# The one-hots of src made by ScalarE instead of VectorE in a graph network kernel

**Profile.** One profiled execution on the slowest core, in us unless ns is written; L12 is line 12 of the kernel. 1 busy time (PEld: TensorE's weight loads), 2 busy tenths in 40 slices (PEclk: granted clock), 3 DMA queues, 4 the chain that ended last, 5 costly groups with the idle time before them and its releaser, 6 DMA issues. The chain is left out here.

```text
span 15601.1 us, 192376 instructions
## 1 busy us (share of the span) xinstructions
PE 9810.6 (63%) x69155; PEld 7617.3 (49%) x69156; DVE 6006.3 (38%) x9944; ACT 1954.9 (13%) x3786; POOL 7435.0 (48%) x7503
## 2 busy tenths in 40 slices
PE   5666666666666666666666666855555545555557
PEld 2555555555554455555555455633333333444445
DVE  2333333344445333333334444233333333333334
ACT  0000000000000000000000000143333333233332
POOL 2455554444432544555544442156666666555552
PEclk8787878877777778887778777566767666777776
DMA  2000000000001000000000000011111111111110
GB/s 31 18 18 18 18 18 18 17 15 15 15 15 21 16 16 16 17 17 17 17 14 14 15 14 19 19 41 42 42 42 42 42 42 41 36 34 34 34 36 19
DMA packets 455178, 380.53 MB, mean 24 GB/s; under 512 B 279005, under 2 KB 353213, under 8 KB 454838
## 3 DMA queue, kind: packets, MB, share of 16 engines
q0 software_dynamic: 236000, 172.50, 6.8%
q1 hardware_dynamic: 217470, 202.74, 4.6%
q10 hardware_dynamic: 1384, 0.18, 0.0%
HBM read 364.68 MB, written 10.21 MB: 24 GB/s over the span
## 5 line engine op out<-in xcount | busy, mean ns | idle before, releaser
L662 PE MATMUL banks<-work,store 128*128 128x224 bf16 x42000 | 5382.9, 282 | 2768.9 <-issue 2746.7
L662 PEld LDWEIGHTS banks<-work,store 128*128 128x128 bf16 x42000 | 4187.1, 105 | 3642.4 <-issue 3269.8
L864 POOL DMA_INDIRECT big<-hn_table,src_i x3125 | 3046.5, 975 | 2431.5 <-PEq L923 1361.1
L637 POOL DMA_INDIRECT big<-p_table,src_i x2125 | 2159.0, 1016 | 2471.2 <-PEq L682 1816.6
L637 POOL DMA_INDIRECT big<-h_table,src_i x2125 | 2159.5, 1016 | 2436.3 <-PEq L682 1816.2
L736 DVE SCALAR_TENSOR_TENSOR hot<-dst_f,win_base,banks 128x1536 bf16<-128x1536 f32 (+1 forms) x934 | 1741.7, 1894 | 2996.0 <-PE banks L679 2932.7
L920 PE MATMUL banks<-hot,big 128*64 128x128 f32 x8550 | 1468.0, 330 | 1715.6 <-issue 1654.9
L920 PEld LDWEIGHTS banks<-hot,big 128*64 128x64 f32 x8550 | 1262.1, 171 | 1990.0 <-issue 1975.0
L1018 DVE SCALAR_TENSOR_TENSOR hot<-dst_f,win_base,banks 128x1664 f32<-128x1664 f32 (+1 forms) x467 | 875.4, 1897 | 3113.2 <-remote 2911.4
L716 DVE TENSOR_REDUCE picked<-banks 128x64 f32<-128x896 f32 x500 | 542.3, 1085 | 2582.4 <-remote 2299.2
L707 DVE TENSOR_SCALAR store<-store,node_key 128x512 bf16<-128x512 f16 x3500 | 1012.7, 357 | 9.0 <-DMA store<-sel_dram 9.0
(11 more groups left out here) (178 smaller groups left out, 4900.4 us busy)
## 6 DMA issues: line engine op xcount, KB each, us to landing
shared<-in_edge SPq DMA_DIRECT2D x125, 800.0 KB
store<-sel_dram SPq DMA_DIRECT2D x250, 256.0 KB
big<-hn_table,src_i POOLq DMA_INDIRECT x3125
big<-p_table,src_i POOLq DMA_INDIRECT x2125
big<-h_table,src_i POOLq DMA_INDIRECT x2125
store<-sel_dram SPq DMA_DIRECT2D x250, 28.0 KB
store<-in_x SPq DMA_DIRECT2D x10, 625.0 KB
src_i<-in_src SPq DMA_DIRECT2D x375, 12.5 KB
```

Source lines behind the costliest of these rows:

```text
L637: pool.indirect_dma_start(buf[u][:, j, 0:ROW0], None, table, bass.IndirectOffsetOnAxis(ap=src_i[u][:, j:j + 1], axis=0),).then_inc(gathere ...
L662: pe.matmul(o, low_hot[gr][:, h, e], table0[:, h:HI1 * HI2:HI2, part:part + H], start=(h == 0 and part == HI), stop=False)
L864: pool.indirect_dma_start(buf[u][:, j, 0:F], None, table, bass.IndirectOffsetOnAxis(ap=src_i[u][:, j:j + 1], axis=0),).then_inc(gathered[u ...
```

**Timings so far.**

| | before |
|---|---|
| median of 3 runs (lowest to highest) | 15604.64 us (15596.02 to 15605.51) |
| profiled execution, its span | 15602.82 us, 15601.1 us |
| TensorE matmuls busy | 9810.6 us (63%) |
| VectorE busy | 6006.3 us (38%) |
| ScalarE busy | 1954.9 us (13%) |
| GpSimd busy | 7435.0 us (48%) |

**Task.**

```python
def mean_aggregate(x, src, dst, num_nodes):
    msgs = x[src]
    summed = jax.ops.segment_sum(msgs, dst, num_segments=num_nodes)
    deg = jax.ops.segment_sum(jnp.ones((src.shape[0],), x.dtype), dst, num_segments=num_nodes)
    return summed / jnp.maximum(deg, 1.0)[:, None]

h = x @ W_lin + b_lin
h = jnp.tanh(mean_aggregate(h, src, dst, N) @ W1_agg + h @ W1_root + b1)
out = jnp.tanh(mean_aggregate(h, src, dst, N) @ W2_agg + h @ W2_root + b2)
x = layernorm(x + out)
# second layer: m = h[src] * ssp(ssp(edge @ We1.T + be1) @ We2.T + be2), then segment_sum by dst
```

**Patch.** ScalarE makes both kinds of one-hot of src in two steps: the distance of a digit from the partition's key, by Abs with a negative key as bias, into scratch that lies in the unused half of the dst one-hots' buffers; then Relu of 1 minus the distance, which is 1 where they are equal and 0 elsewhere. The seven key rows of a group go in three portions (3, 3 and 1 rows), each distance instruction covering one row and each Relu one portion. The first portion's distances come ahead of the wait for the buffer. VectorE's comparisons are gone; its other work keeps its order, and TensorE's, GpSimd's and SyncE's programs are as before.

```diff
-        node_key = sb("node_key", [P, HI2])
+        node_off = sb("node_off", [P, HI2])
...
+        OFFS = ((0, 3), (3, 6), (6, 7))
+        key_off = [hot[k % 2][:, :, :].rearrange("p j w -> p (j w)").bitcast(F16)[:, (13 - k % 2) * WIN:(13 - k % 2) * WIN + (b - a) * GE]
+                   .rearrange("p (h e) -> p h e", h=b - a) for k, (a, b) in enumerate(OFFS)]
+        hi_off = hot[0][0:HI1, :, :].rearrange("p j w -> p (j w)").bitcast(F16)[:, 13 * WIN + GE:13 * WIN + 2 * GE]
...
-                pool.iota(node_key_i[:, :], pattern=[[P, HI2]], base=0, channel_multiplier=1)
+                pool.iota(node_off_i[:, :], pattern=[[-P, HI2]], base=0, channel_multiplier=-1)
...
+                @block.scalar
+                def _(act):
+                    def low_hots(gr, n, turn, u):
+                        es = slice(gr * GE, (gr + 1) * GE)
+                        if gr == 0:
+                            act.wait_ge(keys_in[u], 32 * turn)
+                        act.sem_inc(waited, 1)
+                        for k, (a, b) in enumerate(OFFS):
+                            act.drain()
+                            for h in range(a, b):
+                                act.activation(key_off[k][:, h - a, :], key_in[u][:, es], ACT.Abs,
+                                               bias=node_off[:, h:h + 1])
+                            if b == HI2:
+                                act.activation(hi_off, hi_in[u][:, es], ACT.Abs, bias=node_off[0:HI1, 0:1])
+                            act.drain()
+                            if k == 0 and (not isinstance(n, int) or n > 0):
+                                act.wait_ge(pick_psum[gr], n)
+                            act.activation(low_hot[gr][:, a:b, :], key_off[k], ACT.Relu, bias=1.0, scale=-1.0)
+                        act.activation(hi_hot[gr], hi_off, ACT.Relu, bias=1.0,
+                                       scale=-1.0).then_inc(low_made[gr], 1)
...
-                    def low_hots(gr, turn, u):
-                        es = slice(gr * GE, (gr + 1) * GE)
-                        dve.wait_ge(keys_in[u], 32 * turn)
-                        dve.sem_inc(waited, 1)
-                        for h in range(HI2):
-                            dve.tensor_scalar(low_hot[gr][:, h, :], key_in[u][:, es], node_key[:, h:h + 1], None,
-                                              ALU.is_equal)
-                        dve.tensor_scalar(hi_hot[gr], hi_in[u][:, es], node_key[0:HI1, 0:1], None,
-                                          ALU.is_equal).then_inc(low_made[gr], 1)
...
                         parts(u)
-                        if inside(n + 1):
-                            low_hots(1, turn_of(g, u + 1), (u + 1) % 2)
                         add_up(n)
                         if inside(n + 1):
                             take(0, n + 1)
-                        if inside(n + 2):
-                            low_hots(0, turn_of(g, u + 2), u % 2)
```

More of the change, by code:

```diff
@@ L159, in gnn_kernel @@
                 .rearrange("p (j w) -> p j w", w=WIN) for h, (a, b) in enumerate(HALVES)]
-        node_key = sb("node_key", [P, HI2])
-        node_key_i = sb("node_key_i", [P, HI2], I32)
+        node_off = sb("node_off", [P, HI2])
+        node_off_i = sb("node_off_i", [P, HI2], I32)
         others = sb("others", [HI1, HI1, H], BF16)
@@ L486, in _ @@
                 dve.tensor_copy(win_base[:, :], win_base_i[:, :])
-                dve.tensor_copy(node_key[:, :], node_key_i[:, :])
+                dve.tensor_copy(node_off[:, :], node_off_i[:, :])
                 dve.wait_ge(weights_in, ALL_IN)
@@ L646, in _, with body @@
                         body(n, n // bufs, n % bufs)
+                @block.scalar
[18 more added lines that the diff above has]
+                                       scale=-1.0).then_inc(low_made[gr], 1)
+                    def body(n, g, u):
+                        for gr in range(2):
+                            low_hots(gr, n, turn_of(g, u), u % 2)
+                    for u in range(bufs):
+                        body(u, 0, u)
+                    with act.Fori(1, turns) as g:
+                        for u in range(bufs):
+                            body(bufs * g + u, g, u)
+                    for n in range(bufs * turns, NB):
+                        body(n, n // bufs, n % bufs)
                 @block.tensor
@@ L777, in _ @@
                         dve.sem_inc(pick_taken[gr], 1)
-                    low_hots(0, 1, 0)
-                    low_hots(1, 1, 0)
                     take(0, 0)
-                    low_hots(0, 1, 1)
                     with dve.Fori(0, turns) as g:
```

**Forecast.** The prediction took TensorE's instruction stream to bound the pick stages: VectorE's removed comparisons worth about 0, ScalarE's added work fitting with some 4 us to spare. So no change, 15605 us, 8 times in 10 between 15520 and 15720 us.

**Outcome.** Run time went up by 2.7%.

The changed kernel takes 16030.86 us (median of 8 runs, 16022.68 to 16037.28) against 15601.21 us (8 runs, 15596.02 to 15617.08): a ratio of 1.0274, with a 95% interval of 1.0263 to 1.0286. It is slower by 430 us, and no change was forecast. The difference lies in the two pick stages and nowhere else: from its first to its last pick or scatter matmul, one stage took 4664.4 us and the other 4663.1 us, and they now take 4879.3 and 4880.4 us, 432 us more in all.

The account below looks back on a forecast made before the run.

Parts of the forecast that it names:

- TensorE sets the pace in the pick stages and waits for no one-hot of src: Two pick stages: TensorE's instruction stream bounds the time; no pick matmul waits for a one-hot of src.
- 1187.7 us of its idle time: Pick matmuls, 600 to 4800 us: TensorE idle time released by nothing on another engine, 1187.7 us.
- removing the comparisons, which are not on TensorE's path, is worth about 0: VectorE, pick stages: 3500 comparisons go, 1012.7 us, about 4.9 us a block; VectorE only waits longer, so worth about 0.
- fewer collisions of VectorE with GpSimd could shorten the stages a little: Pick stages: possible small gain, no size given; chance of faster by over 0.2% was 0.2.
- ScalarE has the time for the one-hots: ScalarE, pick stages: about 10 us of work a group, 20 us a block, some 4 us to spare in the tightest block.
- some 8 forecast: ScalarE, per group: only some 8 us of its work follow the buffer's release, since the first three distances go ahead.
- The price of an activation: ScalarE: 549 ns for 512 columns, giving at most 8.8 us a group before an estimated 1 us of drains.
- The rival named: ScalarE needs 14 us after release, TensorE waits some 2 us in half of 500 groups: about 16100 us; slower's chance 0.26.

**Why the prediction was wrong.**

The main cause: VectorE's comparisons for group 0 ran into GpSimd's second gather in four blocks of five (201 of 250) and held it for 1.5 us, and with that collision TensorE got through 121.5 matmuls on average in the 24 us behind a block's first gather; without it, through 85 (the changed kernel) or 96 (comparisons left out and nothing put on ScalarE). Nearly all the loss lies in the blocks with one visit, which last 34.97 us with the held gather and 37.53 us without. Comparisons put back on scratch, in the changed kernel, bring the ratio from 1.0274 down to 1.0059, nearly four fifths of the loss, though their results are thrown away. With all comparisons left out and nothing put on ScalarE the kernel came to 1.0258 of the time before; with group 0's alone kept, 0.9999; with VectorE busy for as long at that place by an operation that does not hold GpSimd, 1.0261.

Point by point:

- That TensorE sets the pace in the pick stages and waits for no one-hot of src: right, before and after. But 1187.7 us of its idle time from 600 to 4800 us had no releaser in the profile, and the prediction took that as given. By an estimate from one block it is nearly all in slow stretches of TensorE beside the gathers: 10.9 us without a matmul in such a stretch of 13.14 us, times the 113 blocks in that window, is some 1230 us. They are what the change lengthened. The unexplained wait was the one to look into.
- That removing the comparisons, which are not on TensorE's path, is worth about 0: this is the step that failed. The comparisons were off the path by every wait that the profile names, and yet their removal cost 2.58% by itself, by what they no longer did to a third engine, GpSimd.
- That fewer collisions of VectorE with GpSimd could shorten the stages a little: the wrong sign. The starts of a block's 17 gathers lay 19.97 us apart from first to last in place of 21.48 us (medians), and the kernel was slower.
- That ScalarE has the time for the one-hots: right. In the block looked at, group 1's one-hots were ready 7.7 us after the release, against some 8 forecast, and TensorE came 8.5 us later. The price of an activation was too low (713 ns for 512 columns, where 549 had been the bound), but a Relu of 1536 columns took 1.48 us where the same bound gives 1.65, and the error was hidden.
- The rival named, ScalarE ready only 14 us after the release and 16100 us, is near the measured 16030.86 us, but by a way that did not occur.
- Not in the sum at all: ScalarE's instructions have a price though nobody waits for them. 24 activations of one column and 12 drains a block, added to the kernel before, made it 1.0098; two activations of 9.4 us each, 1.0022. The 0.6% that is left when the held gather is back lies between the two; it was not taken apart further.

The kernel before shows the effect by itself, in blocks with two visits, which issue the same instructions with and without a held gather. GpSimd's rows of three that follow each other:

```profile
3495.09 0.94 POOL L637 DMA_INDIRECT big<-p_table,src_i  x1 [18.50 <-PEq L682]
3496.34 0.94 POOL L637 DMA_INDIRECT big<-p_table,src_i  x1 [0.30 <-issue]
...
3536.71 0.94 POOL L637 DMA_INDIRECT big<-p_table,src_i  x1 [20.70 <-PEq L682]
3537.95 2.41 POOL L637 DMA_INDIRECT big<-p_table,src_i  x1 [0.30 <-issue]
...
3577.01 0.94 POOL L637 DMA_INDIRECT big<-p_table,src_i  x1 [17.81 <-PEq L682]
3578.26 0.94 POOL L637 DMA_INDIRECT big<-p_table,src_i  x1 [0.31 <-issue]
```

The block without a held gather lasts from 3495.09 to 3536.71, 41.6 us; the next, with one, to 3577.01, 40.3 us. Over the trace it is 41.61 us (40 blocks without) and 40.23 us (44 with), and 88 and 121.5 matmuls in the 24 us. In the 40 the comparisons were not missing. They began 0.6 to 0.75 us after the first gather's start, while it still ran, and lasted into the second, which took 0.94 us all the same; in the held ones they began 1.1 to 1.7 us after it:

```profile
3495.77 2.15 DVE L707 TENSOR_SCALAR store<-store,node_key 128x512 bf16<-128x512 f16 x7
...
3537.90 1.91 DVE L707 TENSOR_SCALAR store<-store,node_key 128x512 bf16<-128x512 f16 x7
```

So what tells the blocks apart is the hold, and not the presence of the comparisons. One other thing differs: TensorE's granted clock at the first gather was 0.50 to 0.71 in all of the 40 and 1.00 in all of the 44. In the kernel with the comparisons left out, two-visit blocks that start at the one and at the other differ by 97.0 to 98.6 matmuls and 41.07 to 40.86 us, so by that kernel the clock accounts for little of the 33 matmuls and for 0.2 of the 1.4 us. The two kinds of block could have been told apart in the trace ahead of the prediction.

Why a held gather helps TensorE stays open. It is not the gap alone: a pause of 1.5 us that GpSimd made itself behind the first gather left the changed kernel at 1.024, the same pause ahead of the first gather at 1.0245, against 1.0274 without one. What it is in the gathers that slows TensorE is not shown either; shown is that the slow stretch begins among them and ends some 4 us after the last one starts.

The Trainium skill, page "SBUF — State Buffer", section "Who interferes with whom", says that VectorE in a two-port mode, which `tensor_scalar` can enter, and GpSimd exclude each other: whoever issues first has the shared ports for the whole instruction. The trace agrees that they hold each other up: a gather takes 2.44 us beside the comparisons and 0.94 us beside VectorE's `scalar_tensor_tensor`. On who waits, it differs by the recorded starts: a gather that started ahead of the comparisons (814.87 against 815.29) was held all the same, and in the 40 two-visit blocks above comparisons lengthened neither of the two gathers that they met. Here the measurement decides.

**What to carry to other kernels.**

Before work moves off an engine that seems to have time to spare, see which instructions of other engines it holds up today, as work off the path can still pace the engine that is on it. Idle time that no wait explains, and that comes back in every block, deserves a look before the change is priced: here it was where the change struck. A count of matmuls in a fixed stretch shows such a change but does not price it: with a pause between the gathers it rose from 85 to 105, and the ratio fell only from 1.0274 to 1.024, as the gathers ended later too. To learn whether moved work mattered by its result or by its presence, put it back on scratch.

**What the runs showed of the hardware that had not been expected.**

- Behind the first gathers of a row of 17, TensorE can fall from one matmul in 0.1 us to 20 in 16.57 us, with DMA engines only 8% busy and no wait in the profile. In that slow stretch the granted clock falls as well, from 1.00 (2.4 GHz) to a mean of 0.62, between that and the level of 1.2 GHz.
- A row of 16-bit `tensor_scalar` on VectorE that begins behind GpSimd's first gather lengthens the second from 0.94 to 2.44 us, and without this the whole kernel was 2.6% slower; a row that begins while the first gather runs lengthens none.
- ScalarE instructions on a single column, for which no engine waits, slowed the kernel by 1.0% (24 of them and 12 drains a block).
